# Block transposes on VectorE for the attention output of a cross-attention and mixture-of-experts kernel

### Which function is being tuned?

```python
# x: (64, 64, 256), ctx: (64, 64, 256); C = 64 channels, H = 8 heads of D = 8, T = 256 positions
h = layernorm(x)                                  # over T
q, k = rotary(split_heads(Wq @ h + bq)), rotary(split_heads(Wk @ ctx + bk))
v = split_heads(Wv @ ctx + bv)
p = softmax(q @ k.T / sqrt(8))                    # per batch and head, 256 x 256
x = x + Wo @ merge_heads(p @ v) + bo              # einsum 'oc,bct->bot'
y = layernorm(x)                                  # 4096 tokens of 256
p2 = softmax(y @ Wr.T + bias)                     # 16 experts, top 2, weights normed
x = x + sum_over_top2(w * (silu(y Wg_e) * (y Wu_e)) Wd_e) + (silu(y sWg) * (y sWu)) sWd
```

### What does the change do?

VectorE transposes `bank_o` in blocks of 32x32 straight to `O`, so that each of the four pairs of heads stays in its own 32 partitions, with position modulo 32 as the partition within. It takes the reciprocals and multiplies as before, but out of `O`, into one `On` that packs the 16 columns of a batch side by side for a pair of batches. A second block transpose turns `On` into `OT`. Rows of `OT` thereby mix the two batches within each 32, so the projection takes `w_o`, a zeroed matrix filled by eight small DMAs from the same weights. The TensorE transposes and the two ScalarE copies go, and with them their semaphores; the waits on `bank_a` and `bank_b` that stood for them are dropped. `prob` and `gate` get buffers of their own.

```diff
+        w_o = sb("w_o", [P, P])
         O = sb("O", [P, T])
         rden = sb("rden", [P, 16])
-        On = [sb(f"On{i}", [P, 2, P]) for i in range(2)]
+        On = sb("On", [P, T])
...
+        prob = sb("prob", [P, 4, TT])[:]
+        gate = sb("gate", [P, 2, TT])[:]
...
+        def by_head(t):
+
+            return t[:].rearrange("p (q r) -> p q r", r=32)[:, :, 0:2 * D + 2].rearrange("p q (g e) -> p q g e", g=2)
+
+        def by_batch(t):
+
+            return t[:].rearrange("p (q b g e) -> p q b g e", b=2, g=2, e=D)
...
+                if at.r == 0:
+                    sp.wait_ge(s_zero, 11)
+                    for q in range(4):
+                        for b in range(2):
+                            row = 32 * q + 16 * b
+                            sp.dma_start(w_o[row:row + 16, C * b:C * b + C],
+                                         w6[16 * q:16 * q + 16, 5, :]).then_inc(s_wo, 16)
...
+            pieces.append((w_o[:], 0.0))
...
-                    if k == 2 and at.has(-1):
-
-                        wait(act, s_PV, at.value(2, 0))
-                        wait(act, s_T1, at.value(1, -1))
-                        nc.scalar.activation(O[:], bank_o[:, 0:T], ACT.Copy).then_inc(s_Oe, 1)
...
-                    if k == 7 and at.r % 2 == 0 and at.has(-2):
-
-                        wait(act, s_BT, at.pairs(-2, add=1))
-                        wait(act, s_WO, at.pairs(-2))
-                        nc.scalar.activation(OT[:], bank_b[:, 0:T], ACT.Copy).then_inc(s_BTe, 1)
...
+                    if k == 3 and at.has(-1):
+
+                        wait(dve, s_PV, at.value(2, 0))
+                        wait(dve, s_On, at.value(1, -1))
+                        nc.vector.transpose(O[:], bank_o[:, 0:T]).then_inc(s_Oe, 1)
+                    if k == 4 and at.has(-1):
+                        wait(dve, s_Oe, at.value(1, 0))
+                        nc.vector.reciprocal(rden[:].rearrange("p (q g) -> p q g", g=2),
+                                             by_head(O)[:, :, :, D]).then_inc(s_rc, 1)
                     if k == 5 and at.has(-1):
-                        o = bank_a[:, 0:T].rearrange("p (a j e) -> p a j e", a=2, e=32)[:, :, :, 0:2 * D + 2]
-                        o = o.rearrange("p a j (g e) -> p a j g e", g=2)
-
-                        wait(dve, s_T1, at.value(1, 0))
-                        wait(dve, s_On, at.value(1, -1))
-                        nc.vector.reciprocal(rden[:].rearrange("p (a j g) -> p a j g", a=2, g=2),
-                                             o[:, :, :, :, D]).then_inc(s_rc, 1)
                         wait(dve, s_rc, at.value(1, 0))
-                        half = at.mod(2, -1)
-                        if half == 0:
-
-                            wait(dve, s_BT, at.pairs(-1, add=-1))
+                        if at.mod(2, -1) == 0:
+                            wait(dve, s_OT, at.pairs(-1))
                         nc.vector.tensor_tensor(
-                            On[at.odd_pair(-1)][:, :, C * half:C * half + C]
-                            .rearrange("p a (j g e) -> p a j g e", g=2, e=D), o[:, :, :, :, 0:D],
-                            rden[:].rearrange("p (a j g o) -> p a j g o", a=2, g=2, o=1)
-                            .to_broadcast([P, 2, H // 2, 2, D]),
+                            by_batch(On)[:, :, at.mod(2, -1)], by_head(O)[:, :, :, 0:D],
+                            rden[:].rearrange("p (q g o) -> p q g o", g=2, o=1).to_broadcast([P, T // 32, 2, D]),
                             ALU.mult).then_inc(s_On, 1)
+                    if k == 6 and at.r % 2 == 0 and at.has(-2):
+
+                        wait(dve, s_On, at.value(1, 0))
+                        wait(dve, s_WO, at.pairs(-2))
+                        nc.vector.transpose(OT[:], On[:]).then_inc(s_OT, 1)
...
-                        held(at, bank_b, (s_BTe, at.pairs(-3, add=1), NP))
-                        nc.tensor.matmul(bank_b[:, 0:T], w[:, 5, :], OT[:], start=True, stop=True).then_inc(s_WO, 1)
+                        if at.r == 3:
+                            pe.wait_ge(s_wo, 16 * 8)
+                        held(at, bank_b, (s_OT, at.pairs(-3, add=1), NP))
+                        nc.tensor.matmul(bank_b[:, 0:T], w_o[:], OT[:], start=True, stop=True).then_inc(s_WO, 1)
...
-                    if k == 4 and at.has(-1):
-
-                        wait(pe, s_Oe, at.value(1, 0))
-                        held(at, bank_a, (s_tme, at.value(1, 2), NB))
-                        if (at.r - 1, 6) in PLACED and not at.has(1):
-                            wait(pe, s_rt, placed(PLACED.index((at.r - 1, 6)), 1) - 1)
-                        for t in range(2):
-                            last = nc.tensor.transpose(bank_a[:, P * t:P * t + P], O[:, P * t:P * t + P], ident[:])
-                        last.then_inc(s_T1, 1)
...
-                    if even and k == 6 and at.has(-2):
-
-                        wait(pe, s_On, at.value(1, 0))
-                        held(at, bank_b, (s_rope, at.value(1, 7), NB))
-                        if at.i is None:
-                            wait(pe, s_lge, at.pairs(-6, add=1))
-                        for t in range(2):
-                            last = nc.tensor.transpose(bank_b[:, P * t:P * t + P], On[at.odd_pair(-2)][:, t, :], ident[:])
-                        last.then_inc(s_BT, 1)
```

More of the change, by code:

```diff
@@ L215, in xattn_moe @@
         owner, first_row = table[:, 0], table[:, 1]
-        prob = On[0][:, 0, :].rearrange("p (k n) -> p k n", n=TT)
-        gate = On[1][:, 1, 0:2 * TT].rearrange("p (k n) -> p k n", n=TT)
+        prob = sb("prob", [P, 4, TT])[:]
+        gate = sb("gate", [P, 2, TT])[:]
         Lm, Le = Pr[4], Pr[5]
@@ L294, in xattn_moe @@
         s_Oe = sem("s_Oe")
-        s_T1 = sem("s_T1")
         s_rc = sem("s_rc")
         s_On = sem("s_On")
-        s_BT = sem("s_BT")
-        s_BTe = sem("s_BTe")
+        s_OT = sem("s_OT")
+        s_wo = sem("s_wo")
         s_WO = sem("s_WO")
@@ L1240, in step @@
                         dve.wait_ge(s_PV, 2 * NB)
-                        dve.wait_ge(s_BT, NP)
                         nc.vector.tensor_tensor(prob[:, 1, :], m1[:, 1, :], m1[:, 0, :], ALU.subtract)
@@ L1349, in readers @@
                 if bank is bank_a:
[L1350 to L1354, removed]
+                    return ((s_tme, at.value(1, 1), NB), (s_Ve, at.pairs(0 if even else 1, add=1), NP))
+                norm = -8 if even else -7
+                return ((s_rope, at.value(1, 6), NB), (s_x2, at.pairs(-4 if even else -5, add=1), NP),
                         (s_xte, at.pairs(norm if even else -7, add=1), NP), (s_lge, at.pairs(norm, add=1), NP))
@@ L1485, in step @@
                             wait(pe, s_rt, placed(PLACED.index((at.r - 1, 6)), 1) - 1)
-                        held(at, bank_a, (s_On, at.value(1, -1), NB) if even else (s_Ve, at.pairs(1, add=1), NP))
+                        held(at, bank_a, (s_Ve, at.pairs(0 if even else 1, add=1), NP))
                         nc.tensor.transpose(bank_a[:].bitcast(BF16)[0:4 * H, 0:P],
@@ L1514, in step @@
                         wait(pe, s_cv[p], at.turns(2, 4, 16, 16))
-                        held(at, bank_a, (s_On, at.value(1, 0), NB))
-                        if at.i is None:
-                            wait(pe, s_tme, at.value(1, 2))
+                        held(at, bank_a, (s_tme, at.value(1, 2), NB))
                         for s in range(2):
```

### Where does the old version spend its time?

The page is one execution under the profiler, slowest core; times in us unless marked ns, Lnnn a source line. Parts: engine busy times, 40 slices in busy tenths (PEclk is TensorE's granted clock), DMA queues, the critical chain, the costliest instruction groups (busy, mean ns, idle before and its releaser), DMA issues.

```text
span 737.8 us, 19461 instructions
## 1 busy us (share of the span) xinstructions
PE 686.1 (93%) x5967; PEld 482.5 (65%) x5967; DVE 583.4 (79%) x1535; ACT 521.9 (71%) x1211; POOL 471.0 (64%) x817
## 2 busy tenths in 40 slices
PE   2689999999999999999999999999778999999995
PEld 1456666666666656666666666665467888888784
DVE  6789999999899889989989988998347544466566
ACT  3278988989888888888898888877631355554440
POOL 3676777766877768778777787762542046565552
PEclk9999999999999999999999999999998999999997
DMA  5666544444546463444545445442282345688774
GB/s 158 183 184 199 154 132 138 132 137 145 176 141 190 137 189 125 154 144 144 167 133 155 139 154 161 125 143 91 66 280 99 106 137 168 216 257 280 228 230 145
DMA packets 97146, 118.81 MB, mean 161 GB/s; under 512 B 12820, under 2 KB 81303, under 8 KB 97048
## 3 DMA queue, kind: packets, MB, share of 16 engines
q1 hardware_dynamic: 89684, 100.16, 44.3%
q0 software_dynamic: 6864, 16.93, 6.5%
q10 hardware_dynamic: 500, 0.49, 0.3%
HBM read 76.87 MB, written 42.11 MB: 161 GB/s over the span
## 4 chain that ended last, share of the span: by engine, by line
PE 57%; DVE 14%; issue 12%; ACT 7%; DMA 4%; another core or an unknown queue 0%; SPq 0%; POOL 0%; DVEq 0%; ACTq 0%; POOLq 0%
PE bank_st L1586 9%; PE bank_o L1386 8%; PE bank_st L1462 8%; PE bank_s L1401 8%; DVE M L1167 8%; PE bank_s L1604 5%; PE bank_st L1364 4%; ACT Pr L835 4%; DMA QK<-Mt 3%; PE bank_b L1443 2%; PE bank_s L1371 2%; PE bank_b L1478 2%; PE bank_b L1574 1%; PE bank_a L1574 1%; DVE work L1223 1%
## 5 line engine op out<-in xcount | busy, mean ns | idle before, releaser
L1167 DVE TENSOR_REDUCE M<-bank_s 128x2 f32<-128x512 f32 x512 | 340.2, 681 | 40.2 <-PE bank_s L1401 36.3
L835 ACT ACTIVATE Pr<-bank_st 128x512 f32<-128x512 f32 x503 | 291.4, 595 | 28.2 <-PE bank_st L1462 22.6
L1401 PE MATMUL bank_s<-QK 72*128 72x256 bf16 x1024 | 189.5, 275 | 10.1 <-DMA QK<-parts 6.6
L1462 PE MATMUL bank_st<-QK 98*128 98x256 bf16 x1006 | 194.0, 274 | 3.9 <-DMA QK<-Mt 2.5
L1386 PE MATMUL bank_o<-Pr,wide 128*32 128x256 f32 x2048 | 137.8, 384 | 0.5 <-ACT Pr L835 0.5
L1462 PEld LDWEIGHTS bank_st<-QK 98*128 98x128 bf16 x1006 | 81.6, 97 | 75.5 <-ACT Pr L835 29.0
L771 POOL DMA_INDIRECT results<-Pr,ids_out x79 | 78.6, 995 | 81.3 <-issue 43.8
L1401 PEld LDWEIGHTS bank_s<-QK 72*128 72x128 bf16 x1024 | 95.3, 98 | 38.7 <-DVE M L1167 14.8
L739 POOL TENSOR_TENSOR work<-turned,tab 128x256 f32<-128x256 f32 x62 | 45.7, 737 | 86.2 <-ACT turned L801 84.0
L1586 PE MATMUL bank_st<-QK,xn 128*128 x316 | 82.4, 383 | 0.8 <-issue 0.6
L694 POOL DMA_INDIRECT slots<-ring,slot x64 | 64.3, 1005 | 29.0 <-issue 13.0
(11 more groups left out here) (178 smaller groups left out, 1095.3 us busy)
## 6 DMA issues: line engine op xcount, KB each, us to landing
QK<-parts SPq DMA_DIRECT2D x127, 288.0 KB
parts<-parts_sb SPq DMA_DIRECT2D x64, 192.0 KB, 2.4
wide<-slots SPq DMA_DIRECT2D x79, 130.0 KB
ctx_kv<-ctx_dram SPq DMA_DIRECT2D x64, 128.0 KB, 2.7
xT_all<-results SPq DMA_DIRECT2D x14, 512.0 KB
QK<-w_gu SPq DMA_DIRECT2D x8, 512.0 KB
parts<-parts_sb SPq DMA_DIRECT2D x31, 128.0 KB, 2.7
X<-x_dram SPq DMA_DIRECT2D x7, 512.0 KB, 5.3
```

Of the source, the lines that this page charges most:

```text
L835: nc.scalar.activation(Pr[k][:], bank_of_scores(at.r, k)[:], ACT.Exp, scale=SCALE).then_inc(s_exp, 1)
L1167: nc.vector.tensor_reduce(M[:, c, 2 * ORDER[k]:2 * ORDER[k] + 2], bank_s[S_BANK[c][k]][:].rearrange("p (a s) -> p a s", a=2), AX.X, ALU.ma ...
L1401: last = nc.tensor.matmul(bank_s[S_BANK[at.mod(2)][k]][:, T * t:T * t + T], Q[c][0:KR, ORDER[k], P * t:P * t + P], K[c][0:KR, ORDER[k], :] ...
L1462: last = nc.tensor.matmul(bank_of_scores(at.r, k)[:, T * s:T * s + T], K[c][0:MROW + 2, ORDER[k], P * s:P * s + P], Q[c][0:MROW + 2, ORDER ...
```

### What were the times without the change?

| | before |
|---|---|
| time, median of 3 runs (lowest to highest) | 722.09 us (721.24 to 723.33) |
| span of the profiled execution | 737.8 us |
| PE busy | 686.1 us, 93% of the span |
| PE weight loads busy | 482.5 us, 65% |
| DVE busy | 583.4 us, 79% |
| ACT busy | 521.9 us, 71% |
| POOL busy | 471.0 us, 64% |
| chain that ended last, by engine | PE 57%, DVE 14%, issue 12%, ACT 7%, DMA 4% |

### What happened to the run time?

Slower: a run takes 1.7% more time than it did.

The changed kernel takes 734.21 us (median of 4 runs, 733.11 to 734.37), the kernel before 721.66 us (median of 4, 719.11 to 723.33). The ratio is 1.0172, with a 95% interval of 1.0143 to 1.0201: 12.5 us slower. Some executions of a kernel are slower as a whole, and a run more than 1.5% above the fastest of its kernel is left out of every ratio.

What follows compares the result with a forecast made beforehand. It took TensorE as nearly full before the change and VectorE as the limit after it, with a period 0.14 us longer over 60 batches: 722 + 8 = 730 us, range 718 to 745 us.

Steps and rivals of the forecast that it cites:

- the main term: VectorE in the attention: need rises from 7.05 to 7.71 us a batch, lengthening the period 0.14 us, some 8 us overall.
- The size of the addition: VectorE's two block transposes in the attention: 0.45 + 0.21 = 0.66 us more work a batch.
- its way to the other side: Attention: SBUF reads shorten transposes and multiplication, scores start earlier; period 7.6 us, about 714 us; chance of faster 0.19.
- The gaps: VectorE in the attention: bursts and few score banks limit it to about 98% busy, so 7.71 becomes 7.87 us.
- the first: TensorE in the attention: nearly full at 394.0 of 400 us; three fewer transposes gain 0.3 to 0.5 us a batch.
- TensorE's gain: Attention: 0.3 to 0.5 us a batch from dropped transposes, mostly waited away as VectorE's need fills the old period.

### Why was the prediction right, and where it was not?

**The cause.** The kernel became 12.5 us slower for two reasons. VectorE's work per batch of the attention rose from 7.04 to 7.50 us, by the two block transposes and by stalls of one multiplication, and with that the period of a batch from 7.66 to 7.80 us, 0.14 us or 8 us over 57 periods. And eight small loads on the sync queue delayed the operands of the scores at the start: with these loads issued later, and nothing else changed, the kernel took 728.7 us instead of 734.2 us. Undone one after the other by medians: the loads' place 5.5 us, the stalls of one multiplication 4.7 us, the transposes 4.4 us. What then is left, a kernel that no longer turns the data and computes something else, stands 1.4 to 1.9 us below the kernel before. From the experts' first matmul to the end its profiled execution took 148.4 us, that of the kernel with the transposes 145.6 us, so I estimate what freeing TensorE and ScalarE was worth at up to 5 us; only 1 us of that lies in the period (7.64 against 7.66 us).

**The direction and the main term held.** The prediction said that VectorE has no room for two transposes, that its need grows to the old period, and that the period lengthens by 0.14 us. The period did lengthen by 0.14 us. VectorE's reductions, which had waited 28.2 us for score matmuls between 100 and 500 us, waited 2.3 us. Making one transpose twice, with the loads and the multiplication moved, cost 21.5 us more, with VectorE busy for 391.75 of 400 us, so further work on VectorE is paid for in large part once it carries them.

**The size of the addition was off.** It was put at 0.66 us a batch; 0.46 us were measured. A transpose lasts 0.436 us, but the next instruction starts 0.36 us after it began, and this is what it costs VectorE: 0.36 + 0.18 = 0.54 us a batch. On the other side stands 0.15 us a batch of stalls, 9.4 us over 64 batches, that the prediction didn't have: 23 multiplications took 0.69 us instead of 0.28 us, because with both sources in SBUF they lasted until 0.15 us behind the end of a GpSimd multiplication. The prediction held, as its way to the other side, that reads out of SBUF might make the multiplication shorter. With the multiplication moved one slot ahead all took about 0.29 us, and the kernel gained 4.7 us. The transposes and the stalls make 0.69 us, 0.23 us more than measured. Part of that is seen: the reductions' mean went from 682 to 674 ns, 0.06 us a batch, the reciprocal's from 247 to 227 ns, 0.02 us, and the record of an instruction runs some 0.07 us into the next one wherever VectorE has no gap, which it has less often now. The rest I can't account for.

**The gaps were guessed too small.** The prediction let VectorE be busy for 98% of the period, from the one stretch in which it had been. In the changed kernel it is 96%: 7.50 us of work in 7.80 us. Of the 15.5 us that VectorE stood idle between 100 and 500 us, 6.6 us were a wait for ScalarE's copy `turned` that it had not had before the change. The smaller work and the larger gaps cancel, and so 0.14 us came out; that it came out to the hundredth is luck.

**The step that failed was the first: that TensorE is the nearly full engine of the attention and would gain 0.3 to 0.5 us a batch.** Its 394 busy of 400 us were read as a full engine. With the loads and the multiplication moved, both transposes of VectorE cut to one column, and none on TensorE, the period is 7.64 us against 7.66 us, and the kernel takes 719.6 us against 721.5 us. TensorE had gaps that the busy time doesn't show. From 100 to 500 us its weight loads waited 21.6 us for the exponentials before the change, 51.8 us in that kernel: the freed time became waiting at the banks that TensorE shares with ScalarE and VectorE. The prediction had TensorE's gain waited away because of VectorE's new work; it is waited away without that work too. What exactly holds the period at 7.64 us is open. It is not VectorE's transposes and not ScalarE's two copies, for both were taken away. VectorE's other work stays a rival: with the transposes cut to one column it still worked 7.14 us a batch, and in 18 of 51 steps, of 8.3 to 8.5 us each, it was idle for only 0.34 us, mostly waiting for `turned`. The order of the work around the banks is another. Neither is shown.

**A term was missing: the loads.** It was put at nothing. The diff showed eight more issues on the sync engine, which also feeds the scores, and the prediction didn't price them. They held the queue for 4.78 us; TensorE stood still for 3.94 us instead of 1.48 us, its granted clock was then 0.68 between 50 and 60 us, with pairs of matmuls 0.43 us apart instead of 0.22 us. The kernel before with only these loads added showed the same wait (3.86 us), nearly the same clock (0.67) and its first product 5.1 us later. This term is what put the time above the forecast of 730 us: with the loads issued later the changed kernel takes 728.7 us.

### What carries over to other kernels?

A busy share near 100% on TensorE doesn't show that TensorE is the limit: look at what its weight loads wait for, and ask what they would wait for if the work were gone. Room on an engine is used up by degrees. Here VectorE was idle for some 7% without the transposes; the first 0.29 us of work a batch lengthened the period by a third of it, until 4% were idle, and the next 0.47 us by two thirds. When an operand moves from a bank to SBUF, look for operations of GpSimd at the same moment, and price every small load by the queue that it joins and by what stands behind it there.

### What did the runs show of the hardware?

- A VectorE transpose of 128x256 float32 in 32x32 blocks took 0.436 us out of a bank and 0.435 us out of SBUF, and the next instruction began 0.36 us after its start where VectorE had no wait. The Trainium skill, page "Vector Engine (DVE) Microarchitecture Reference", section "The reshape front-end and per-opcode configuration", says that the transpose sustains one element per cycle and lane. The trace agrees in kind: statistics over 256 float32 columns, one pass over them as well, took 0.417 us.
- A VectorE multiplication with both sources in SBUF took 0.28 us alone and 0.69 us when it began during a GpSimd multiplication of 0.73 us with two sources in SBUF (23 of 23), and it ended 0.15 us behind that one. With one source in a bank the same overlap left it at 0.29 us (23 of 23).
- Eight loads of 16 rows of 64 values held the sync queue for 4.78 us. Seven of the issues took 0.42 to 0.55 us each and one 1.41 us; loads of a whole matrix took 0.49 us (`X`) and 0.80 us (Q and K).
- A wait of TensorE of 3.9 us was followed by a granted clock of 0.68 between 50 and 60 us, over 6 us of it at the lower level (1.2 GHz); after waits of 1.3 and 1.5 us at the same place it was 1.00 there.
